# First gate/up weights on a second DMA queue, and the last output row in two column halves

### Which function is being tuned?

```python
x = x + _L0_cond_ref(...)   # gated MLP, 512 -> 1376 -> 512, with a LoRA adapter per row
x = x + _L1_cond_ref(...)   # 512x512 with eight routed LoRA experts
x = x + _L2_cond_ref(...)   # attention, 32 query and 8 key heads, paged cache
x = x + _L3_cond_ref(...)   # y[b] = x[b] @ weight[adapter_ids[b]].T, 512x512 per row
# block 1:  gate = x @ W_gate.T + lora;  up = x @ W_up.T + lora;  down(silu(gate) * up)
```

### Which lines change?

The two 256 KB loads of the first feature tile (gate, then up) leave SyncE's queue and are issued by ScalarE, ahead of its first wait. On SyncE the second half of x chunk 0 takes the second place, the adapter numbers stay third, and x chunk 1 is fourth. At the end the last row's projection is made in two halves of 256 output columns, in PSUM banks 3 and 0, each with its own addition and its own store of 128 KB.

```diff
+LAST_BANKS = (3, 0)
             sp.dma_start(xT[:, 0, halves(0)], ap["xT"][:, 0, halves(0)]).then_inc(s_x0, 16)
-            sp.dma_start(w_up_in[0][:, 0], ap["w_up"][0, :, 0]).then_inc(s_w0, 16)
+            sp.dma_start(xT[:, 0, halves(1)], ap["xT"][:, 0, halves(1)]).then_inc(s_x[0], 16)
             sp.dma_start(lora_id[:], ap["lora_id"]).then_inc(s_ids, 16)
-            sp.dma_start(w_up_in[0][:, 1], ap["w_up"][0, :, 1]).then_inc(s_wu[0], 16)
-            sp.dma_start(xT[:, 0, halves(1)], ap["xT"][:, 0, halves(1)]).then_inc(s_x[0], 16)
             load_x(1)
...
-            for b in range(2, B):
+            for b in range(2, B - 1):
                 store(b)
-            sp.wait_ge(s_out, 16 * B)
+            for k in range(2):
+                sp.wait_ge(s_y, B + k)
+                sp.dma_start(ap["out"][B - 1][:, cut(k, H // 2)], y[:, B - 1, cut(k, H // 2)]).then_inc(s_out, 16)
+            sp.wait_ge(s_out, 16 * (B + 1))
...
+            act.dma_start(w_up_in[0][:, 0], ap["w_up"][0, :, 0]).then_inc(s_w0, 16)
+            act.dma_start(w_up_in[0][:, 1], ap["w_up"][0, :, 1]).then_inc(s_wu[0], 16)
             act.wait_ge(s_x0, 16)
...
-                dve.tensor_tensor(y[:, b, :], ps[:, 2 + b % 2, :], acc[:, b, :], ALU.add).then_inc(s_y, 1)
+                if b < B - 1:
+                    dve.tensor_tensor(y[:, b, :], ps[:, 2 + b % 2, :], acc[:, b, :], ALU.add).then_inc(s_y, 1)
+                else:
+                    for k in range(2):
+                        dve.wait_ge(s_m3, b + 1 + k)
+                        dve.tensor_tensor(y[:, b, cut(k, H // 2)], ps[:, LAST_BANKS[k], 0:H // 2],
+                                          acc[:, b, cut(k, H // 2)], ALU.add).then_inc(s_y, 1)
...
-                for c in range(C):
-                    ins = mm3(ps[:, 2 + b % 2, :], both(x2T[b % 4], c), both(w3[b % 3], c), c == 0, c == C - 1)
-                ins.then_inc(s_m3, 1)
+                for k in range(2 if b == B - 1 else 1):
+                    bank, n = (LAST_BANKS[k], H // 2) if b == B - 1 else (2 + b % 2, H)
+                    for c in range(C):
+                        ins = mm3(ps[:, bank, 0:n], both(x2T[b % 4], c), both(w3[b % 3], c, cut(k, n)), c == 0, c == C - 1)
+                    ins.then_inc(s_m3, 1)
```

### What does the profiler show before the change?

How to read it: one execution, slowest core, us unless ns; L and a number is a source line. 1 busy time by engine, 2 the same in 40 slices (tenths; PEclk the granted TensorE clock), 3 DMA queues, 4 the chain that set the end, 5 groups by cost and what they waited for, 6 DMA issues and landing times.

```text
span 1330.1 us, 23926 instructions
## 1 busy us (share of the span) xinstructions
PE 1310.3 (99%) x7240; PEld 1135.2 (85%) x7240; DVE 1000.8 (75%) x2232; ACT 772.3 (58%) x1561; POOL 916.1 (69%) x1097
## 2 busy tenths in 40 slices
PE   8999999999999999999999999999999999999998
PEld 7788877878878888888888888888888888888886
DVE  4644422978878888788888888887888788887876
ACT  4744310466666666666666666666666666655574
POOL 0333143778887778778877887788778877887762
PEclk9999999999999999999999999999999999999999
DMA  8666575345556555655555555566555655545545
GB/s 198 224 234 229 193 263 186 103 128 163 155 159 181 152 164 152 191 158 157 163 167 156 165 172 170 157 164 175 162 160 146 187 157 163 156 137 149 140 159 190
DMA packets 266216, 225.62 MB, mean 170 GB/s; under 512 B 149254, under 2 KB 226183, under 8 KB 262919
## 3 DMA queue, kind: packets, MB, share of 16 engines
q1 hardware_dynamic: 262024, 190.91, 50.3%
q0 software_dynamic: 4096, 33.56, 7.4%
HBM read 185.07 MB, written 72.89 MB: 194 GB/s over the span
## 4 chain that ended last, share of the span: by engine, by line
PE 90%; DVE 5%; issue 1%; ACT 1%; POOL 1%; DMA 1%; SPq 0%; DVEq 0%; POOLq 0%; ACTq 0%
PE ps L1334 22%; PE ps L1335 22%; PE ps L1336 22%; PE ps L1539 8%; PE ps L1623 6%; PE ps L1543 4%; PE ps L1528 2%; POOL prob L698 1%; PE ps L1356 1%; DVE w_lo L985 1%; PE ps L1534 1%; DVE prob L1257 1%; POOL q_rot L645 0%; PE ps L1436 0%; PE ps L1435 0%
## 5 line engine op out<-in xcount | busy, mean ns | idle before, releaser
L1257 DVE CUSTOM_DVE_ANT_0 prob<-ps,row_mask,neg_scale 128x640 f32<-128x640 f32 x256 | 223.8, 883 | 55.9 <-PE ps L1336 49.5
L932 ACT ACTIVATE prob<-prob,neg_max 128x640 f32<-128x640 f32 x256 | 212.4, 830 | 69.2 <-DVE neg_max L1257 68.7
L698 POOL TENSOR_SCALAR prob<-prob,row_inv 128x640 f32<-128x640 f32 x256 | 203.3, 808 | 40.6 <-DVE row_inv L1265 36.9
L665 POOL TENSOR_TENSOR pT_lo<-pT_lo,pT_hi 128x1024 fp32r<-128x1024 f32 x63 | 152.2, 2415 | 80.3 <-ACT pT_hi L719 80.3
L601 POOL DMA_DIRECT2D kv_rows<-in_kv x128 | 62.5, 489 | 148.6 <-issue 106.1
L1334 PE MATMUL ps<-kT_hi,qT_hi 128*128 128x320 f32 x512 | 158.9, 310 | 1.5 <-ACT acc L719 1.1
L1335 PE MATMUL ps<-kT_lo,qT_hi 128*128 128x320 f32 x512 | 158.2, 309 | 0.0
L1336 PE MATMUL ps<-kT_hi,qT_lo 128*128 128x320 f32 x512 | 158.0, 309 | 0.0
L1334 PE MATMUL ps<-pT_hi,v_hi 128*128 128x512 f32 x320 | 131.7, 412 | 0.5 <-POOL pT_lo L665 0.5
L719 ACT ACTIVATE qT_hi<-ps 128x512 fp32r<-128x512 f32 x64 | 38.2, 597 | 156.6 <-PE ps L1528 156.6
L1336 PE MATMUL ps<-pT_hi,v_lo 128*128 128x512 f32 x320 | 126.4, 395 | 0.0
(11 more groups left out here) (248 smaller groups left out, 3751.5 us busy)
## 6 DMA issues: line engine op xcount, KB each, us to landing
kv_rows<-in_kv POOLq DMA_DIRECT2D x128, 256.0 KB, 4.6
prob_rows<-prob_turned SPq DMA_DIRECT2D x63, 512.0 KB, 2.6
pT_lo<-prob_rows SPq DMA_DIRECT2D x252, 128.0 KB, 2.8
k_in<-kv_rows SPq DMA_DIRECT2D x256, 64.0 KB, 3.1
v_in<-kv_rows SPq DMA_DIRECT2D x64, 256.0 KB, 3.5
wq_in<-in_wq SPq DMA_DIRECT2D x32, 384.0 KB, 4.4
row_mask<-mask_rows SPq DMA_DIRECT2D x64, 160.0 KB, 3.7
w_in<-in_w SPq DMA_DIRECT2D x9, 1024.0 KB, 6.3
```

The source lines that it names most:

```text
L665: gp.tensor_tensor(late(pTl), f32(late(pTl)), f32(late(pTh)), ALU.subtract).then_inc(s_ll, 1)
L698: gp.tensor_scalar(prob[:, h, :], prob[:, h, :], row_inv[:, h:h + 1], 1.0, ALU.mult, ALU.mult).then_inc(s_pn, 1)
L932: act.activation(prob[:, h, :], prob[:, h, :], ACT.Exp, bias=neg_max[:, h:h + 1], scale=-1.0, accum_out=row_sum[:, h:h + 1]).then_inc(s_e, 1)
L1257: dve.tensor_tensor_reduce(out=prob[:, h, :].rearrange("p (k n) -> p k n", k=2), in0=ps[:, bank:bank + 2, 0:KHALF], in1=row_mask[u][:].rea ...
```

### What were the times without the change?

| what | value |
|---|---|
| median of 3 runs | 1331.07 us (1330.66 to 1331.66) |
| the profiled execution, its own time | 1331.73 us |
| its span | 1330.1 us |
| PE busy | 1310.3 us (99%) |
| DVE, ACT, POOL busy | 75%, 58%, 69% |
| granted TensorE clock | 1.0 of full speed |

### What did the forecast say?

With TensorE busy 99% of the span, only its start and the tail were taken to count. Gains of 0.3 us (chunk 2's landing) and 0.4 us (tail) gave 1331.07 - 0.7 = 1330.4 us, range 1329.2 to 1331.6.

### What happened to the run time?

The edit hardly moved the run time (+0.17%).

| | before | after |
|---|---|---|
| median of 20 runs each | 1331.12 us (1330.53 to 1334.29) | 1333.46 us (1332.13 to 1336.0) |
| ratio | | 1.0017, 95% interval 1.001 to 1.0024 |
| the profiled execution, its own time | 1331.73 us | 1333.02 us |
| its span | 1330.1 us | 1331.4 us |
| PE busy | 1310.3 us | 1310.7 us |

The change costs 2.3 us (1.3 to 3.2 us by the interval), where 0.7 us less was forecast. TensorE's work is the same; the time is waiting.

The account below looks back on a forecast made before the run.

Parts of the forecast that it names:

- only the start and the end of the kernel count: Whole kernel: TensorE is busy 99% of the span, so only its start and the tail matter, each a few microseconds.
- the first matmuls' wait for weights is not the last wait of the start, and that chunk 2 of x sets it: Start: the last wait, 0.47 us ending at 16.10, is for chunk 2; an earlier first matmul mostly lengthens that wait.
- the adapter numbers keep their place and so the issue of chunk 2 hardly moves: Start, SyncE's queue: the adapter numbers stay third, so chunk 2's issue at 9.16 us hardly moves.
- 0.3 us is won from chunk 2's landing by starting the bytes ahead of it on two queues: Start: part of chunk 2's 4.54 us landing is backlog; two queues win an estimated 0.3 us, at most about 1 us.
- the halved last row wins 0.4 us: Tail: matmuls lose 0.1 us, last addition gives back 0.34, half-size last store an estimated 0.2; about 0.4 us won.
- The way to the other side that was named: Start: adapter numbers land later than 2.10 us, SyncE issues behind them slip 1 us or more, ending at about 1331.8 us.
- within 0.2% of the kernel before: Whole kernel's time: the outcome given a chance of 0.93, against 0.04 for faster and 0.03 for slower.

### Why was the prediction wrong?

**That only the start and the end of the kernel count: right.** TensorE was busy 1310.3 us before and 1310.7 after, and the lateness that the start gave it, 1.51 us, was still 1.53 us at a matmul near 294 us.

**That the first matmuls' wait for weights is not the last wait of the start, and that chunk 2 of x sets it: right.** In the changed kernel the wait for the up weights fell from 1.6 to 0.3 us in the list of waits, and the kernel did not get faster by it. The last wait is still for chunk 2. It was smaller in the kernel before than the 0.47 us that were read for it, which is idle time of the weight loads: the two matmuls around it started 0.43 us apart (15.67 and 16.10) instead of 0.23, so 0.2 us of TensorE's time hung on it.

**That the adapter numbers keep their place and so the issue of chunk 2 hardly moves: wrong, and this is the step that failed.** It took a place on one queue for a place in the service of the DMA engines. The numbers kept the third place on SyncE's queue and their issue at 1.84 us, but took 3.77 us to land instead of 2.10. SyncE waits for them before it can address the adapter loads, so chunk 2 was issued at 10.84 us instead of 9.16 and first used at 17.61 instead of 16.10. This is the main cause of the 2.3 us: 1.51 us of it is seen at that matmul in the traces. Five runs bear it out, held against a kernel before of 1330.7 to 1331.0 us:

- The new loads alone, without the halved last row, made the kernel 2.4 us slower (1333.12 us).
- The same order with the weights back on SyncE's queue, behind the numbers, gave 2.37 us for the numbers and 1331.03 us in all.
- The numbers ahead of everything, with both queues kept, gave 1329.38 us.
- With ScalarE's two loads held back until the numbers were there, these landed in 2.39 us and chunk 2 was issued at 9.47. The kernel still took 1332.65 us, because the weights then came late and TensorE worked at half clock for 6 us.
- The kernel before with its numbers held back by a second read, and no second queue, used chunk 2 3.70 us late and lost 4.5 us.

The bytes moved up to the landing fit this: 0.57 MB before, about the two loads of 256 KB ahead on SyncE's queue, and 1.09 MB after, about four. The Trainium skill, DMA: Bandwidth & Descriptors, section Queues, rings and completion order, states that each DMA engine takes turns between the queues that it has work for, a packet at a time. The traces agree in what that leads to here: a small read behind two loads, with as much again on the other queue, waits for about both. They do not show the order of the packets.

**That 0.3 us is won from chunk 2's landing by starting the bytes ahead of it on two queues: not shown.** It went from 4.54 to 4.37 us, a gain of 0.17. But it was 4.36 us with only the last row changed, where the loads were those of the kernel before, and 4.30 us with all loads on one queue in the new order. The second queue won nothing that can be told from scatter, and that the sign came out is luck.

**That the halved last row wins 0.4 us: not realised.** The matmuls lost 0.12 us, as counted (from the first start to the end that releases the addition, 3.03 us before and 3.15 after). The last addition took 0.42 us, not half of 0.69, and the store landed in 1.7 us instead of 2.0. Up to the landing that makes a gain of about 0.4 us. But from the last row's first matmul to the end of the span it was 9.12 us before (1330.1 less 1320.98), 9.14 after, and 9.16 with only the last row changed. What was won up to the landing came back behind it. SyncE's list of waits for the end of the program shows where (columns: who waited, for whom, us in total, times, longest us), first before, then after:

```profile
SPq L58 <- PEq L58: 3.1, 1, 3.1
SPq L58 <- DMA out_y<-y: 1.7, 1, 1.7
```

```profile
SPq L59 <- PEq L59: 3.6, 1, 3.6
SPq L59 <- DMA out_y<-y: 1.4, 1, 1.4
```

The wait for the last store got 0.3 us shorter and the wait for TensorE's sequencer behind it 0.5 us longer; it was 3.6 us with only the last row changed, too. Why it grew these traces do not show. The halved last row alone measured 1331.00 us against 1330.74, a ratio of 1.0002 (0.9993 to 1.0011).

**The way to the other side that was named, a later landing of the adapter numbers with every SyncE issue slipping, is what happened.** It was priced at 1 us or more and 1331.8 us, and not made the main case. Those two figures do not meet: 1 us on top of the forecast of 1330.4 is 1331.4, and 1331.8 takes a slip of 1.4 and lies above the stated range. The delay of the landing was 1.67 us, and neither gain offset it. The time did stay within 0.2% of the kernel before, but so it would have with a gain or a loss of twice the forecast, and that says nothing for the steps.

**What stays open.** The traces show 1.51 us at the start of chunk 2, and the medians differ by 2.34 us. The interval reaches down to 1.3 us, so the two do not contradict each other, but that of the new loads alone reaches only to 1.6 us. Traces of different executions also drift against each other in the middle of the span: from the first matmul on chunk 2 to the first of the last row it was 1304.88 us in the kernel before, 1304.65 in the changed one, 1304.02 with all loads on one queue in the new order and 1303.49 with ScalarE waiting. The trace of the kernel before is the longest there, and its execution was 0.6 us above the median. Against the one-queue kernel, whose chunk 2 started at 16.14, the last row of the changed kernel started 2.10 us later (1322.26 less 1320.16).

A part may come from TensorE's clock. Three of the twenty timed executions of the changed kernel had a mean granted clock of 0.996 or 0.997, at 1334.5, 1335.7 and 1336.0 us, and none of 53 executions of the kernel before was under 0.998. The changed kernel has a longer wait at the start (1.70 us at once), and with ScalarE waiting a wait of 2.81 us was followed by half clock. This is a guess, as no trace here is of one of those three executions, and it could explain little: the other seventeen have a median of 1333.10 us, still 2.0 us above the kernel before.

### What carries over to other kernels?

Before loads are moved to a second queue, look for a small read on the first queue whose answer other loads wait for: here it then waited for about what was ahead on both queues. Put such a read first; here that took the whole loss away. Not tried here: to issue chunks 2 and 3 ahead of the wait for the numbers. In the kernel before, 5.2 us lay between the landing of the numbers at 3.94 and the issue of chunk 2 at 9.16, most of it the issues of the eight adapter loads.

Removing the first wait of a chain gains nothing while a later wait ends at the same time, and a last store cut in half has to be priced to the end of the span, not to its landing.

### What did the runs show of the hardware?

- The same read of a few bytes took at most 1.8 us to land when it was first on its queue, 2.10 to 2.41 us behind two loads of 256 KB, 3.77 us behind two such loads with two more on a second queue, and 3.40 us when issued at 4.27 us behind a backlog on one queue. What was ahead of it made the difference.
- The Trainium skill, DMA: Bandwidth & Descriptors, section Issuing engines are not separate DMA queues, states that starting DMAs from several engines saves only the issue time, as all run on the same 16 DMA engines. Here the first 20 us moved no more bytes with two queues (208 GB/s on average against 221), and the second queue did harm.
- With the first weights held back, TensorE's granted clock, 1.00 until 8.0 us, fell to 0.50 (1.2 GHz) while TensorE was idle for 2.81 us up to 8.96. It stayed at 0.50 until 15 us, over 6 us of unbroken work. Fourteen matmuls took 2.8 us more by it, as much as the wait itself.
